# Rows of v and of the attended values moved inside SBUF, attending in blocks of 32 rows, and v's rest channels convolved on TensorE

## What was changed

The eight taps of v_rest on VectorE become matrix multiplications on TensorE: v_rest is laid out as 32 channels of two image rows, as k_rest already is, and `convolve_pairs` convolves two rows at once every second step; ScalarE takes the result into one buffer. Rows of v go from the convolved tile straight to `v_in` by 11 transfers for v0 and 10 for v_rest, issued by SyncE, a head now lying as 128 rows and 64 rows in place of 96 and 96. Attending is 24 blocks of 32 rows, each in 32 partitions of a bank. Attended rows go to their channels by 8 transfers inside SBUF, the rest channels to both halves of the partitions. `project` then takes the rest channels of two banks by the two halves. The norms of k are stored in the new order of rows. In the diff below `attend`, `project` and the DVE loop are shown in their main lines.

```diff
-CHUNK_HALVES, OWN_HALVES, ROW_PAIRS = "own chunks, others", "own chunks 0 and 1, 2 and 3", "32 channels of two rows"
+OWN_HALVES, ROW_PAIRS = "own chunks 0 and 1, 2 and 3", "32 channels of two rows"
 TILES = {"k0": (8, C, None), "q0": (4, 0, None), "q_rest": (2, P, OWN_HALVES), "k_rest": (8, C + P, ROW_PAIRS),
-         "v0": (8, 2 * C, None), "v_rest": (4, 2 * C + P, CHUNK_HALVES)}
+         "v0": (8, 2 * C, None), "v_rest": (8, 2 * C + P, ROW_PAIRS)}
 NAMES = list(TILES)
 SLOTS = {name: n for name, (n, _, _) in TILES.items()}
-FILLS = {"k0": 4, "q0": 2, "q_rest": 2, "k_rest": 4, "v0": 4, "v_rest": 2}
+FILLS = {"k0": 4, "q0": 2, "q_rest": 2, "k_rest": 4, "v0": 4, "v_rest": 4}
...
-USED_BY = {"k0": "v0", "q0": "v_rest"}
+USED_BY = {"k0": "v0", "k_rest": "v_rest"}
+PAIR_TILES = ["k_rest", "v_rest"]
...
-STAGE1_BANKS, STAGE2_BANKS = (0, 1, 2, 3, 7), (0, 1, 2, 3)
+STAGE1_BANKS, STAGE2_BANKS = (0, 1, 2, 3, 7), (0, 1, 2, 3, 7)
+PROJ_BANK, ATTENDED = 4, ROW_BLOCKS // 2
...
+        stage2 += [("v_pair", r - 1, e, group) for e in range(2) for group in range(2)] if r % 2 else []
         stage2 += [("attn", 0, j) for j in range(4)] if r == 2 else []
-        stage2 += [("attended", n, j) for n in attended_in(r) for j in range(4)] + fill(steps2[r][ahead:])
+        stage2 += [("attended", n, j) for n in attended_in(r) for j in range(ATTENDED)] + fill(steps2[r][ahead:])
...
+def rest_runs():
+    runs = []
+    for h in range(V0_HEADS, HEADS):
+        first, last = max(HC * h - P, 0), HC * (h + 1) - P
+        for half in range(2):
+            for c in range(first, last, 8):
+                at = LK - OWN * (last - first) * (2 - half) + OWN * (c - first)
+                if runs and runs[-1][:2] == (h, half) and c % QUAD and at != LA:
+                    runs[-1] = runs[-1][:4] + (runs[-1][4] + 8,)
+                else:
+                    runs.append((h, half, at, c, 8))
+    return runs
...
-        v_in = [m.rearrange("p (h w) -> p h w", w=W) for m in (
-            u_mem[0:LP, u_start["k_rest"]:u_start["k_rest"] + 2 * HEADS * W], qk_mem[0:LP, 0:2 * HEADS * W])]
+        v_in = [m.rearrange("p (n w) -> p n w", w=W) for m in (
+            u_mem[:, u_start["q0"]:u_start["q0"] + (HEADS + HEADS // 2) * W], qk_mem[:, 0:(HEADS + HEADS // 2) * W])]
+        def v_part(h, at, n):
+            start, slot = (at, h) if at < LA else (LB * (h % 2) + at - LA, HEADS + h // 2)
+            return slice(start, start + n), slot
...
-            def store_v0(r):
+            def move_v0(r):
+                to, rows = v_in[r % 2], conv["v0"][r % 2]
                 sp.wait_ge(taps_done["v0"], tap_count("v0", r, LAST))
-                sp.dma_start(v_rows[r, 0:P], conv["v0"][r % 2]).then_inc(v_stored["v0"][r % 2], DMA)
-            def store_v_rest(r):
-                sp.wait_ge(taps_done["v_rest"], tap_count("v_rest", r, LAST))
-                for half in range(2):
-                    sp.dma_start(v_rows[r, P:C, OWN * half:OWN * (half + 1), :], conv["v_rest"][r % 2][REST * half:REST * (half + 1)]).then_inc(
-                        v_stored["v_rest"][r % 2], DMA)
-            def load_v(r, part):
-                q, heads = r % 2, slice(0, V0_HEADS) if part == 0 else slice(V0_HEADS, HEADS)
-                sp.wait_ge(v_stored["v0"][r % 2], DMA * (r // 2 + 1))
-                if part == 1:
-                    sp.wait_ge(v_stored["v_rest"][r % 2], 2 * DMA * (r // 2 + 1))
                 if r == 0:
-                    sp.wait_ge(small_ready, small_index["pair", ROWS1 - 2, 1, 1] + 1)
+                    sp.wait_ge(taps_done["q0"], tap_count("q0", ROWS1 - 1, LAST))
                 elif r == 1:
                     sp.wait_ge(scores_done, ROWS1)
                 else:
-                    sp.wait_ge(small_ready, small_index["attended", r - 2, 3] + 1)
-                rows = v_rows[r].rearrange("c s w -> (c s) w").rearrange("(h p) w -> p h w", p=LP)
-                halves = slice(2 * heads.start, 2 * heads.stop)
-                sp.dma_start(v_in[q][:, halves, :], rows[:, halves, :]).then_inc(v_loaded[part][q], DMA)
+                    sp.wait_ge(small_ready, small_index["attended", r - 2, ATTENDED - 1] + 1)
+                for h in range(V0_HEADS + 1):
+                    for at, n in ((0, LA), (LA, LB)) if h < V0_HEADS else ((0, LB),):
+                        part, slot = v_part(h, at, n)
+                        c = HC * h + at // CHUNKS
+                        sp.dma_start(to[part, slot, :], rows[c:c + n // CHUNKS]).then_inc(v0_moved[r % 2], DMA)
+            def move_v_rest(r):
+                to, rows = v_in[r % 2], conv["v_rest"][0]
+                sp.wait_ge(small_evac, small_index["v_pair", r - r % 2, 1, 1] + 1)
+                for h, half, at, c, n in rest_runs():
+                    part, slot = v_part(h, at, OWN * n)
+                    group, start = c // QUAD, REST * half + QUAD * (r % 2) + c % QUAD
+                    sp.dma_start(to[part, slot, :], rows[start:start + n, OWN * group:OWN * (group + 1)]).then_inc(
+                        v_rest_moved[r % 2], DMA)
...
-            def convolve_pairs(r, e):
-                if r == 0 and e == 0:
+            def convolve_pairs(m, r, e):
+                name = "pair" if m == "k_rest" else "v_pair"
+                if m == "k_rest" and r == 0 and e == 0:
                     pe.wait_ge(diag_made, 2)
-                pe.wait_ge(u_evac, u_count(r + 3, "k_rest"))
+                g = first_set(m) + r
+                if m == "v_rest" and r == 0 and e == 0:
+                    pe.wait_ge(diag_made, 4)
+                pe.wait_ge(u_evac, u_count(g + 3, m))
...
+            def attend(r):
+                def block_of(n):
+                    i, quad = n // 4, n % 4
+                    rows, at = slice(BLOCK * quad, BLOCK * (quad + 1)), W * (i // ATTENDED)
+                    return small_bank(("attended", r, i % ATTENDED))[rows, at:at + W]
+                q, blocks = r % 2, HEADS * LQ // BLOCK
+                pe.wait_ge(v0_moved[q], V0_MOVES * DMA * (r // 2 + 1))
+                pe.wait_ge(v_rest_moved[q], V_REST_MOVES * DMA * (r // 2 + 1))
                 pe.wait_ge(small_evac, small_index["attn", 0, 3] + 1)
-                for j in fills:
-                    f = ("attended", r, j)
-                    free_small(f)
-                    for h in range(2):
-                        if 2 * j + h == V0_HEADS:
-                            pe.wait_ge(v_loaded[1][r % 2], DMA * (r // 2 + 1))
-                        for g in range(2):
-                            mm = pe.matmul(small_bank(f)[0:LQ, W * h:W * (h + 1)], attn_t[:, g, LQ * (2 * j + h):LQ * (2 * j + h + 1)],
-                                           v_in[r % 2][:, 2 * (2 * j + h) + g, :], start=g == 0, stop=g == 1)
-                    mm.then_inc(small_ready, 1)
+                for j in range(ATTENDED):
+                    free_small(("attended", r, j))
+                for n in range(blocks):
+                    pe.matmul(block_of(n), attn_t[:, 0, BLOCK * n:BLOCK * (n + 1)], v_in[q][:, n // 3, :],
+                              start=n < blocks // 2, stop=False, skip_group_check=True)
+                for n in [6 * m + a + 3 * odd for m in range(HEADS // 2) for a in range(3) for odd in range(2)]:
+                    h = n // 3
+                    part, slot = v_part(h, LA, LB)
+                    mm = pe.matmul(block_of(n), attn_t[part, 1, BLOCK * n:BLOCK * (n + 1)], v_in[q][part, slot, :],
+                                   start=False, stop=True, skip_group_check=True)
+                mm.then_inc(small_ready, ATTENDED)
...
+                for half in range(2):
+                    pe.matmul(bank(2)[REST * half:REST * (half + 1)], proj_main[:, P:C], main[:, half:half + 3:2, :], start=not last, stop=False)
+                for g in range(2):
+                    rows = slice(REST * g, REST * (g + 1))
+                    mm = pe.matmul(bank(g), proj_rest[rows, 0:P], rest[rows, 2 * g:2 * g + 2, :], start=False, stop=True)
                     mm.then_inc(proj_ready, 1)
+                for half in range(2):
+                    rows = slice(REST * half, REST * (half + 1))
+                    mm = pe.matmul(bank(2)[rows], proj_rest[rows, P:C], rest[rows, half:half + 3:2, :], start=False, stop=True)
+                mm.then_inc(proj_ready, 1)
...
+                if r % 2:
+                    convolve_pairs("v_rest", r - 1, 0)
+                    convolve_pairs("v_rest", r - 1, 1)
...
+            def take_v_pairs(r):
+                if r:
+                    for q in range(2):
+                        act.wait_ge(v_rest_moved[q], V_REST_MOVES * DMA * (r // 2))
+                else:
+                    used(act, "q0", ROWS1 - 1)
+                for e in range(2):
+                    for group in range(2):
+                        f = ("v_pair", r, e, group)
+                        act.wait_ge(small_ready, small_index[f] + 1)
```

(117 more changed lines are left out.)

131 lines of the change are left out of this document (55 added, 76 removed).

## The program it belongs to

```python
x: (2, 192, 256, 256); HEADS = 8
h = group_norm(x, 32 groups)
qkv = einsum('oc,bchw->bohw', qkv_w, h)          # 576 x 192
qkv = depthwise_conv_3x3(qkv, dw_w, padding='SAME')
q, k, v = split(qkv, 3, axis=1)                  # 192 channels each
q, k, v = (t.reshape(b, HEADS, 192, -1) for t in (q, k, v))
q, k = l2norm(q), l2norm(k)
attn = softmax(einsum('bhcn,bhdn->bhcd', q, k) * temperature)
out = einsum('bhcd,bhdn->bhcn', attn, v).reshape(b, 192, 256, 256)
return x + einsum('oc,bchw->bohw', proj_w, out)
```

## Baseline

| | |
|---|---|
| median of 3 runs | 1728.08 us (1726.9 to 1728.09) |
| profiled execution | 1724.69 us |
| its span, slowest core | 1722.9 us (cores 1703.1 to 1722.9) |
| busy over the span | PE 79%, DVE 88%, ACT 59%, POOL 8% |
| chain that ended last | PE 41%, DVE 22%, DMA 18%, ACT 12%, issue 5% |
| DMA | 175334 packets, 294.03 MB, mean 171 GB/s |

### Its profile

One profiled execution on the slowest core, in us unless ns is written; L12 is line 12 of the kernel. 1 busy time (PEld: TensorE's weight loads), 2 busy tenths in 40 slices (PEclk: granted clock), 3 DMA queues, 4 the chain that ended last, 5 costly groups with the idle time before them and its releaser, 6 DMA issues.

```text
span 1722.9 us, 25211 instructions; the slowest of 8 cores (1703.1 to 1722.9 us)
## 1 busy us (share of the span) xinstructions
PE 1352.8 (79%) x10006; PEld 627.2 (36%) x10006; DVE 1513.1 (88%) x1187; ACT 1012.0 (59%) x2407; POOL 133.3 (8%) x145
## 2 busy tenths in 40 slices
PE   0001688999899998899989989998927998989887
PEld 0001224444344444444444444443404343433432
DVE  5777569998999999999999999996779999999990
ACT  0000547888888889788887978876723434342421
POOL 0000001001010010100101001010000011010111
PEclk9999989999999999999999999999967998989998
DMA  9999444554562563555357356444537999999998
GB/s 309 344 345 269 98 100 105 132 116 87 117 147 57 132 145 86 111 123 127 76 117 157 66 116 141 100 98 107 155 88 199 265 280 296 277 291 288 271 243 242
DMA packets 175334, 294.03 MB, mean 171 GB/s; under 512 B 10288, under 2 KB 152176, under 8 KB 166000
## 3 DMA queue, kind: packets, MB, share of 16 engines
q1 hardware_dynamic: 133024, 196.72, 40.1%
q0 software_dynamic: 26064, 70.53, 21.6%
q10 hardware_dynamic: 16128, 25.17, 4.8%
HBM read 183.32 MB, written 50.34 MB: 136 GB/s over the span
## 4 chain that ended last, share of the span: by engine, by line
PE 41%; DVE 22%; DMA 18%; ACT 12%; issue 5%; SPq 2%; POOL 0%; ACTq 0%; DVEq 0%
DVE conv_mem L1126 19%; PE psum L535 16%; PE psum L540 9%; DMA x_ring<-x_k 8%; DMA u_mem<-x_k 7%; PE psum L621 5%; PE psum L561 5%; PE psum L579 4%; ACT conv_mem L829 3%; DVE qk_mem L1043 2%; ACT qk_mem L788 2%; ACT u_mem L775 1%; ACT result L829 1%; ACT ao_main L801 1%; ACT conv_mem L813 1%
## 5 line engine op out<-in xcount | busy, mean ns | idle before, releaser
L1126 DVE SCALAR_TENSOR_TENSOR conv_mem<-u_mem,taps,conv_mem 128x2048 f32<-128x2048 f32 (+2 forms) x700 | 1047.0, 1566 | 72.4 <-DMA conv_mem<-second_mem 36.4
L535 PE MATMUL psum<-x_ring,w_main 128*128 128x512 f32 (+2 forms) x1512 | 417.6, 576 | 75.9 <-DMA x_ring<-x_k 34.1
L775 ACT ACTIVATE u_mem<-psum,u_bias 128x512 f32<-128x512 f32 (+1 forms) x412 | 246.1, 668 | 165.6 <-PE psum L540 163.5
L1126 DVE SCALAR_TENSOR_TENSOR result<-u_mem,taps,result 128x2048 f32<-128x2048 f32 (+1 forms) x140 | 248.7, 1811 | 10.4 <-DMA result<-ao_rest 6.7
L540 PE MATMUL psum<-x_ring,w_rest 64*128 64x512 f32 (+2 forms) x1512 | 239.8, 588 | 0.0
L535 PEld LDWEIGHTS psum<-x_ring,w_main 128*128 128x128 f32 (+2 forms) x1512 | 136.1, 148 | 264.9 <-issue 150.4
L829 ACT ACTIVATE conv_mem<-conv_mem 128x256 f32<-128x256 f32 x436 | 179.2, 451 | 1.0
L561 PE MATMUL psum<-u_mem,pair_diag 64*64 64x512 f32 x1536 | 172.2, 592 | 1.4 <-issue 1.4
L621 PE MATMUL psum<-qk_mem 128*32 128x192 f32 (+2 forms) x2880 | 141.1, 351 | 36.7 <-ACT ao_main L801 36.7
L1043 DVE BATCH_NORM_STATS2 qk_mem<-u_mem 128x6 f32<-128x512 f32 x192 | 116.2, 678 | 40.7 <-DMA u_mem<-x_k 40.7
L621 PEld LDWEIGHTS psum<-qk_mem 128*32 128x32 f32 x2880 | 106.9, 124 | 78.2 <-ACT ao_main L801 40.3
(11 more groups left out here) (119 smaller groups left out, 1299.8 us busy)
## 6 DMA issues: line engine op xcount, KB each, us to landing
u_mem<-x_k SPq DMA_DIRECT2D x23, 2048.0 KB, 19.6
x_ring<-x_k SPq DMA_DIRECT2D x34, 1024.0 KB, 10.0
conv_mem<-second_mem POOLq DMA_DIRECT2D x22, 1024.0 KB, 8.1
x_ring<-x_v SPq DMA_DIRECT2D x18, 1024.0 KB, 9.5
x_ring<-x_k SPq DMA_DIRECT2D x68, 256.0 KB, 10.8
v_rows<-conv_mem SPq DMA_DIRECT2D x16, 1024.0 KB, 6.1
a_rows<-conv_mem ACTq DMA_DIRECT2D x15, 768.0 KB, 9.6
conv_mem<-ao_rest POOLq DMA_DIRECT2D x22, 512.0 KB, 5.1
```

The source lines that it names most:

```text
L535: pe.matmul(to, w_main[:, c:c + width], x_ring[:, x_set % 2, s:s + 2 * chunks - 1:2, :], start=True, stop=False)
L775: ins = act.activation(rows, bank, ACT.Identity, bias=u_bias[:, i:i + 1])
L1126: dve.scalar_tensor_tensor(acc, u[m][:, (g + dy) % 4, :, dx:dx + W], taps[:, i, k:k + 1], before, ALU.mult, ALU.add).then_inc(taps_done[m], 1)
```

## Forecast, written ahead of the run

VectorE bound the second half; TensorE or DMA would replace it. TensorE's 24.7 us plus 1.5 of waits gave 26.2 against 27.7 us a row: 20 us over 13 rows, plus 5 at the end, 1728 - 25 = 1703 us; range 1675 to 1738.

## Timing with the edit

The edit cost 1.6% of the run time.

| | before | changed |
|---|---|---|
| median | 1728.09 us (1726.9 to 1733.28, 4 runs) | 1754 to 1759 us in undisturbed runs |
| ratio | 1 | 1.0157, 95% interval 1.0132 to 1.0183 |
| profiled execution, its span | 1724.69, 1722.9 us | 1755.52, 1753.7 us |
| cores | 1703.1 to 1722.9 us | 1738.5 to 1753.7 us |

Two of the changed kernel's six runs (1795.6 and 1867.6 us) had one die at a lower clock and are left out of the ratio and of all that follows. The change costs 27 us, where 25 us were forecast as won.

What follows compares the result with a forecast made beforehand.

Steps and rivals of the forecast that it cites:

- 25 us were forecast as won: Whole kernel: 20 us won over 13 rows of the second half and 5 us at the end, 1728 to 1703 us.
- the last tap would come 20 us earlier: Second half, from about 1308 us: 13 rows at 26.2 in place of 27.7 us, 1.5 us won on each.
- VectorE was to stop being the limit: Second half: without the 1276 ns taps VectorE needs 18.8 us a row, against 27.7 us before.
- TensorE's sum: TensorE's time for a row in the second half: 24.7 + 5.4 - 4.4 - 1 = 24.7 us.
- The DMA engines were to need 23 us a row: Second half: 5.5 MiB a row takes 20 us at 287 GB/s, estimated as 23 us for the small transfers.
- waits in the order of the queues: Second half: 1.5 us a row added to TensorE's 24.7 us, giving 26.2 us.
- 26.2 was forecast: Time of a row in the second half after the change, in us, against 27.7 before.
- the DMA term in the sum: The estimate that the DMA engines need 23 us a row in the second half.
- The strongest way to the other side: Second half: about 30 transfers issued singly, 16 partitions read at a time, slow moves; 29 us a row, 1745 us; slower 0.21.
- The end was to win 5 us: End of the kernel: the HBM round trip, 9.08 + 8.14 us, becomes one move of some 12 us.
- The 13 rows: Rows between 1308.7 and 1666.6 us before the change, read as 27.7 us of VectorE a row.

## Review

### Why the kernel became slower, and where the prediction was wrong

The main cause: eight small transfers a row, of attended values, issued by ScalarE. It spent 6 to 14 us a row in issuing them (1.4 us for three larger ones before), and meanwhile it took no products out of TensorE's banks. With the same eight transfers issued by GpSimd the kernel took 1721.7 us, 34 us less than the changed kernel's 1754 to 1759; with the attended rows sent through HBM as before it took 1718.3 us. Undoing it gives back more than the 27 us lost: without it the rest of the change wins 0.6 to 0.8%. The change has a second cost, about 20 us at the end of the kernel, and that one stays in every run that moves v inside SBUF. Medians over the cores, in us:

| kernel | v0's last tap ends | from there to the last attending |
|---|---|---|
| before | 1653.6 | 16.8 |
| changed | 1671.9 | 37.8 |
| attended transfers on GpSimd | 1637.6 | 33.1 |
| attended rows through HBM | 1634.6 | 29.2 |

The forecast was that the last tap would come 20 us earlier and that the stretch behind it would lose 5 us.

- VectorE was to stop being the limit once v_rest's taps left it. Right: it was busy 300 of 300 us between 1300 and 1600 us before, and 193 of 300 after.
- TensorE's sum was 24.7 us a row: plus 5.4 for the convolution of pairs, attending from 8.9 to 4.5, the projection 1 us less. Right: the convolution takes 10.5 us for two rows, attending 2.8 + 1.9 = 4.7 us, and all matmuls of two rows 47.8 us (10.5 of convolution, 9.4 attending, 10.3 projecting, 11.8 + 5.8 products), 23.9 a row.
- The DMA engines were to need 23 us a row, an estimate for smaller pieces that no row supported. Too low. Between 1300 and 1600 us the changed kernel's DMA share was 0.86 at 30.2 us a row, 26 us a row of packets: the bytes fell from 7.5 to 5.5 MiB, but nearly all in pieces of 1 KB. On ScalarE's queue the bytes of that stretch fell from 16.54 to 11.40 MB and the packets' time only from 18.0% to 14.9%.
- 1.5 us a row were added for waits in the order of the queues. This is the step that failed. The eight attended transfers were counted, and were priced only as bytes and packets; the time that their issuing takes from ScalarE was not in the sum. The row was 30.2 us where 26.2 was forecast, and 26.6 us in both runs that took these issues off ScalarE: they cost 3.6 us a row. That 26.6 lies so near 26.2 is partly luck, since the DMA term in the sum was 3 us short. The kernel before already had the warning: ScalarE's four kinds of work stand in one order, and a bank is free only when it gets there.
- The strongest way to the other side was that issuing some 30 transfers a row one by one makes the moves slow, 29 us a row and 1745 us. It named the issuing, and its row and time were near the 30.2 and 1755 us measured, but slower had a chance of only 0.21 in all, and its mechanism was another: not slow moves, but an engine kept from its other work. With ten of SyncE's transfers moved to GpSimd, on top of the attended rows through HBM, 1718.3 became 1706.4 us and the row 26.6 became 26.0.
- The end was to win 5 us by one move in place of the round trip through HBM. This step failed too: on the slowest core 17.3 us passed before from v0's last tap (1666.6 us) to the last attending (1683.9), and 37.1 us after (1675.3 to 1712.5). The 21 transfers of the last row were issued one after another from 1688.5 to 1710.6 us, and TensorE waited 15.2 us for them. Issuing ten of them by GpSimd instead did not shorten this end (32.7 us at the median of the cores, 29.2 without that edit), so what sets it beside the issuing is open.
- The 13 rows were said to give 27.7 us a row; 1308.7 to 1666.6 us is 27.5. The row was 27.7 all the same, by the starts of v0's first taps.

What was tried against the cause and fell: the order of SyncE's queue. With the loads of x ahead of v0's transfers the kernel took 1789 us, 30 us more, since SyncE then waits for TensorE (77.5 us in 300, against 25.4 in the changed kernel) with v0's transfers behind it. A kernel with v0's transfers on GpSimd, behind the additions of the input, took 1788 us. The staging in HBM had a virtue that the change gave up: by the program the store could leave the moment the taps were done and free their buffer, while a move straight into `v_in` has to wait until that is free too. The traces have the price as VectorE's wait for v0's transfers: none between 1300 and 1600 us before, 58.7 us in the changed kernel.

The lower clock at the end of the changed kernel (last section) is not the cause either: from the second to the seventh convolution, up to about 1600 us and before it fell, ten rows took 299 us at the median of the cores, and 274 us with the eight transfers on GpSimd, at granted clocks of 0.92 and 0.93 between 1300 and 1600 us on the cores traced. That is 25 of the 34 us; how much of the rest is the clock's is not known.

What is left to the forecast, 1718 or 1722 against 1703 us, is the end. With the attended rows through HBM v0's last tap came 19 us earlier than before the change, where 20 were forecast, and the stretch behind it grew by 12 us, where 5 less were forecast. That the DMA engines hold the row at 26 us there is argued from their share of 1.0, not shown.

### What to carry to other kernels

Price a transfer by three things: bytes, pieces, and the time its issue takes from the engine that issues it, times the number of transfers; then look what stands behind it in that engine's program. ScalarE, which frees banks for TensorE, was the wrong engine to issue eight small transfers a row; GpSimd, 8% busy, issued them at 0.55 us each and the kernel gained 34 us. Price the end of the kernel by itself: what is hidden in the middle, here 21 transfers a row, lies open behind the last tap. And before a long wait is moved ahead of something on an in-order queue, ask what then stands behind it.

### What the runs showed of the hardware

- Issuing is not a small constant. In the kernel before, an issue of 768 KB to HBM or 512 KB from it took 0.33 us on ScalarE; in the changed one an issue of 128 KB inside SBUF took from 0.55 to 3.44 us, 1.4 us in the mean of 67, while SyncE was issuing transfers as well (eleven in 9 to 15 us). On GpSimd the same transfers took 0.55 to 0.63 us each. What makes an issue on ScalarE long was not isolated: its mean stayed at 1.4 us with SyncE issuing 128 us in 250 and not 209, and was 0.9 us with the loads of x ahead of v0's transfers. The Trainium skill, DMA: Bandwidth & Descriptors, section "Issuing engines are not separate DMA queues", has it that issuing from several engines only saves the time of initiating, which is "usually small relative to the DMA itself". Here it was not small: an issue took 1.4 us in the mean beside 5.3 to 7.3 us from issue to landing, eight of them took 6 to 14 us of a 30 us row, and moving them to another engine was worth 34 us. The Trainium skill, DMA: Bandwidth & Descriptors, section "Rules for kernel authors", wants many small transfers made one large one, above all under 64 KB; those here had 128 KB, and the run with the attended rows through HBM, four issues for eight, still took 37 us less.
- Fewer bytes in small pieces saved the DMA engines less time than bytes: the mean packet of SyncE's queue took 71 ns at 1.31 KB before (65.2% of 16 engines' 300 us for 44042 packets) and 63 ns at 0.94 KB after (53.6%, 40615 packets). The queue's bytes fell by 34%, its packets' time by 18%. The loads of x from HBM are in both.
- On one die the granted clock fell late in the changed kernel, to a mean of 0.73 to 0.77 over 1600 to 1750 us on cores 0 to 3 (0.84 or 0.85 on the others, 0.89 to 0.91 on all before). A convolution of pairs then took 14.16 us and not 10.53. In the run with the attended rows through HBM it took 10.53 us to the last. No run isolated what lowered the clock.
